# One step of self-attention's row maxima done earlier, in a one-core decoder-layer kernel

## The chip, the core and the metric

The kernel runs on one core of a Trainium2 chip. A core has TensorE (matmuls, PE in the profile), VectorE (DVE), ScalarE (ACT), GpSimd (POOL) and a queue, SyncE (SP), that here issues every DMA. The engines run side by side; each takes its own instructions strictly in order and waits on semaphores for the others. The metric is the time on the device in microseconds. Before the change it is 2247.81 us, the median of 3 runs (2246.93 to 2250.27).

## What is computed

One post-norm decoder layer on 32 sequences of 256 tokens with 256 features, all in float32:

```python
x = layernorm(x + self_attention(x))          # causal, 16 heads of 16, with biases
x = layernorm(x + cross_attention(x, ctx))    # ctx: 77 tokens, 16 heads of 64, no mask, no bias
x = layernorm(x + ffn(x))                     # [x, -x] -> 1024 -> 1024 -> 256, weights +1 or -1, relu * 2

scores = einsum('bhqd,bhkd->bhqk', q, k) * scale
attn = softmax(where(causal, scores, -inf), axis=-1)
```

Softmax subtracts a row's maximum before it exponentiates. That maximum is what this change moves.

## The kernel before

A first part (the first 230 us or so) splits all weights into a high and a low half for TensorE and works out cross-attention's keys and values for all sequences. Then `attention(i, ...)` runs once for each of the 32 sequences ("images", index `i`; one call is a "turn" below). It is written out five times over, once for each engine; each text is the order of that engine, and semaphores named after their writer (`a_` ScalarE, `d_` VectorE, `pe_` TensorE, `g_` GpSimd) tie them together. Three images are in work at once: turn `i` does the attention of image `i`, the feed-forward layers 0 and 1 of image `f = i - 1`, and layer 2 of image `g = i - 2`. It also prepares self-attention of image `i + 1` (`more` is false only in the last turn). Turns 0, 1 and 31 stand outside the hardware loop.

Self-attention scores are computed twice. *By query* (`scores_by_query(i, n)`, two matmuls, lines 1255 and 1256, for the head pair `n` of 0 to 7): these serve only for the row maxima, which VectorE takes with `self_max(i, n)` (line 852, four instructions and four reads of the accumulator for a pair, `d_mx` counts four). All eight pairs use the same two banks of PSUM, 2 and 3, so the scores of pair `n` wait until `d_mx` has reached `4 n`. *By key* (`scores_by_key`, line 1267): these have the negated maximum as one more row of the stacked queries and go through the exponential. Between them `transposed_max(i, half)` (line 1317) turns the maxima of eight heads, ScalarE negates them (line 604) and a DMA writes them into the stacked queries `q_st` (`stack_max`).

The stacked queries `q_st` and block-diagonal keys `k_bd` of image `i + 1` are assembled by DMAs in turn `i`: SyncE issues them after ScalarE's copy of the second half of the self-attention output (`output_packed(i, 1)`, then `query_stacks_end`, lines 348 and 352, and `key_stacks`, lines 359 and 363, then the store of image `g`, line 403). Six copies of 128 KB go into `k_bd`, each adds 16 to `k_stacked`, 96 a turn:

```python
pe.wait_ge(d_v, nth(i + 1, 1, 1))
pe.wait_ge(q_stacked, nth(i + 1, 112, 112))
pe.wait_ge(k_stacked, nth(i + 1, 96, 96))
next_scores(0)
```

The feed-forward matmuls serve as filling. `layer1_until(f, q0, q1)` issues the quarters `q0` to `q1 - 1` of layer 1 (four matmuls each, lines 1231 and 1232, 32 quarters a turn), `filler2(0..3)` eight matmuls of layer 2 each (lines 1242 and 1243), `filler0` those of layer 0 (line 1214).

The stretch around the change, in the order of TensorE: the output projection of self-attention (line 1200), layer-1 quarters 8 to 15, the transposes of the normalised x1 (line 1180, wait for `d_x1`), quarters 16 and 17, the cross queries (`cross_queries(i, 0..3)`, twelve matmuls each, line 1191), the cross scores (`cross_scores(i, 0..7)`, four matmuls each, line 1339), the transposes of the cross probabilities (line 1357) and the cross output (line 1373). Beside it ScalarE copies the high half of x1's transposes (line 694), VectorE takes the remainder (line 958, `d_x1t`), which the third part of cross queries 0 waits for; VectorE takes the minimum of the (negated) cross scores (line 891), ScalarE the exponential (line 624, `a_e2`), GpSimd scales, and both halves of the transposed probabilities are taken by ScalarE (line 633) and VectorE (line 909). VectorE also normalises x1 (line 832).

Of the kernel before, what the change touches and what calls it, by code (L numbers as in the profile page):

```python
# [25 lines left out]
def decoder_layer(nc, x, ctx, w_qkv, b_qkv, w_proj, b_proj, w_q, w_k, w_v, w_o, k0, k1, k2, s0, s1, s2, out):  # L26
# [26 lines left out]
    with ExitStack() as stack:  # L53
# [718 lines left out]
        def _(dve):  # L772
# [56 lines left out]
            def layer_norm_apply(n, dst, y, done, i):  # L829
                dve.wait_ge(g_rs[n], nth(i, 1, 1))  # L830
                for b in range(TB):
                    dve.tensor_scalar(dst[:, b, :], y[:, b, :], mv[:, n, b, 0:1], rstd[:, n, b:b + 1],  # L832
                                      ALU.subtract, ALU.mult).then_inc(done, 1)
# [7 lines left out]
            def self_max(i, n, bank=2):  # L841

                dve.wait_ge(pe_sq, nth(i, NP, n + 1))
                for e in range(2):
                    h = 2 * n + e
                    for b in range(TB):
                        k = 2 * h + b
                        width = (b + 1) * P
                        if not (isinstance(i, int) and i == 0 and k < 4):
                            dve.wait_ge(d_mx, nth(i, 2 * H, k - 3))  # L850
                        dve.sem_inc(passed_dve, 1)
                        dve.tensor_tensor_reduce(out=junk[:, e, b * P:b * P + width],  # L852
                                                 in0=ps[:, bank + b, e * width:(e + 1) * width],
                                                 in1=causal[:, (1 - b) * P:], scale=1.0, scalar=LOWEST,
                                                 op0=ALU.add, op1=ALU.max, accum_out=row_max[:, b, h:h + 1])\
                           .then_inc(d_mx, 1)
# [57 lines left out]
            def attention(i, first, f, g, more=True):  # L914
                if not first:
                    self_max(i, 6)
                    self_max(i, 7)
# [38 lines left out]
                layer_norm_apply(0, x1, x1, d_x1, i)  # L956
                dve.wait_ge(a_x1t, nth(i, 1, 1))
# [4 lines left out]
                if more:  # L962
                    self_max(i + 1, 0)
                cross_low(i, 0)
                cross_low(i, 1)
                if more:
                    self_max(i + 1, 1)
# [25 lines left out]
                if more:  # L993
                    self_max(i + 1, 2)
                cross_probs_low(i, 1, 0)
                cross_probs_low(i, 1, 1)
                if more:
                    self_max(i + 1, 3)
# [3 lines left out]
                if more:  # L1002
                    self_max(i + 1, 4)
# [7 lines left out]
                if more:  # L1011
                    self_max(i + 1, 5)
# [103 lines left out]
        def _(pe):  # L1116
# [271 lines left out]
            def attention(i, f, g, more=True):  # L1388
# [13 lines left out]
                if f is not None:  # L1402
                    scores_by_query(i, 6)
# [3 lines left out]
                if f is not None:  # L1407
                    scores_by_query(i, 7)
                scores_by_key(i, 3)
                filler2(2)  # L1410
                transposed_max(i, 1)
                if more:
                    transposed_inputs(i + 1)
                filler2(3)
                values(i, 0)
# [34 lines left out]
                layer1_until(f, Z_PJ, Z_LN)  # L1450
                pe.wait_ge(d_x1, nth(i, 2, 2))
# [8 lines left out]

                cross_queries(i, 0)
                if more:
                    pe.wait_ge(d_v, nth(i + 1, 1, 1))
                    pe.wait_ge(q_stacked, nth(i + 1, 112, 112))
                    pe.wait_ge(k_stacked, nth(i + 1, 96, 96))
                next_scores(0)
# [3 lines left out]
                next_scores(1)  # L1470
# [4 lines left out]
                next_scores(2)  # L1475
# [3 lines left out]
                layer1_until(f, Z_XT, 20)  # L1479
# [3 lines left out]
                layer1_until(f, 20, 22)  # L1483
# [6 lines left out]
                next_scores(3)  # L1490
                layer1_until(f, 22, 24)
# [3 lines left out]
                next_scores(4)  # L1495
# [4 lines left out]
                next_scores(5)  # L1500
# [86 lines left out]
```

## Time and profile before

| | |
|---|---|
| median of 3 runs | 2247.81 us |
| the profiled execution | 2247.81 us, of it 2246.1 us span |
| TensorE busy | 2123.1 us, 95% |
| VectorE busy | 1490.1 us, 66% |
| ScalarE busy | 1123.2 us, 50% |
| GpSimd busy | 690.4 us, 31% |
| mean granted TensorE clock | 0.987 |
| DMA | 196.58 MB, 40.0% of the 16 engines' span |

A busy share is the share of the span in which at least one instruction of the engine is under way; matmuls overlap, so a row's duration is longer than the distance to the next. The distance of the starts is the better measure of TensorE's pace. Where TensorE stood still, the time in square brackets at the end of a row of the timeline says for how long and for whom. A turn of the loop takes 61.5 us.

### The profile page before, as it was taken

To read this page: it belongs to the slowest core of one execution; us is meant where nothing else is said; L and a number is where in the kernel's file an instruction comes from. 1 tells how busy PE (TensorE), PEld (TensorE's weight loads), DVE (VectorE), ACT (ScalarE), POOL (GpSimd) and SP (SyncE) were. 2 spreads that over 40 slices of the span, in tenths; PEclk is the share of its full clock that TensorE was granted. 3 is DMA by queue.
4 is the path that set the end of the run, shared out by engine and by line. 5 is a ranking of instruction groups with operands and counts; after the bars stand their busy time and mean duration, and the time that the engine had idled before them with its cause. 6 is when DMAs were issued, how large, how long until landed. Compare 5 with 4: busy or idle time off the path is not lost.

```text
span 2246.1 us, 54585 instructions
## 1 busy us (share of the span) xinstructions
PE 2123.1 (95%) x18572; PEld 1867.3 (83%) x18572; DVE 1490.1 (66%) x4548; ACT 1123.2 (50%) x2568; POOL 690.4 (31%) x847
## 2 busy tenths in 40 slices
PE   7998789999999999999999999999999999999997
PEld 6887578888888888888888888888888888888886
DVE  5454367667776766676677767766776677767663
ACT  5544345554555544555545555544555445555442
POOL 2000223333333333333333333333233333333331
PEclk9999799999999999999999999999999999999999
DMA  8898532233333333332333333333322333333310
GB/s 256 286 298 216 130 72 63 63 65 71 70 51 72 75 75 75 75 66 64 63 66 75 53 64 75 75 75 75 71 65 62 66 71 67 52 74 75 75 43 10
DMA packets 205156, 196.58 MB, mean 88 GB/s; under 512 B 50130, under 2 KB 184306, under 8 KB 205042
## 3 DMA queue, kind: packets, MB, share of 16 engines
q1 hardware_dynamic: 205108, 195.94, 40.0%
q8 instruction: 30, 0.49, 0.1%
q14 instruction: 18, 0.15, 0.0%
HBM read 69.37 MB, written 58.87 MB: 57 GB/s over the span
## 4 chain that ended last, share of the span: by engine, by line
PE 65%; DVE 19%; issue 7%; ACT 4%; POOL 1%; DMA 1%; SPq 1%; DVEq 1%; POOLq 0%
PE ps L1191 13%; PE ps L1373 10%; PE ps L1339 6%; DVE q L879 5%; PE ps L1267 3%; PE ps L1282 3%; PE ps L1214 3%; PE ps L1172 3%; PE ps L1357 2%; PE ps L1200 2%; PE ps L1141 2%; PE ps L1180 2%; PE ps L1231 2%; PE ps L1232 2%; PE ps L1155 2%
## 5 line engine op out<-in xcount | busy, mean ns | idle before, releaser
L1231 PE MATMUL ps<-r_h,w 128*128 128x256 f16 x2048 | 461.9, 273 | 2.1 <-DVE r_l L838 2.1
L1232 PE MATMUL ps<-r_l,w 128*128 128x256 f16 x2048 | 460.6, 273 | 0.0
L852 DVE CUSTOM_DVE_ANT_0 junk<-ps,causal 128x128 bf16<-128x128 f32 (+1 forms) x1024 | 330.8, 356 | 150.7 <-PE ps L1256 140.5
L498 POOL TENSOR_SCALAR_AFFINE_SELECT probs<-probs 128x512 f32<-128x512 f32 x256 | 163.4, 638 | 466.7 <-ACT probs L649 465.1
L624 ACT ACTIVATE p2r<-ps,low 128x77 f32<-128x77 f32 x1024 | 242.3, 340 | 43.9 <-DVE low L891 43.2
L512 POOL TENSOR_TENSOR p<-p2r,inv 128x308 f32<-128x308 f32 x256 | 199.2, 778 | 200.8 <-DVE inv L902 199.4
L1373 PE MATMUL ps<-vo_h,p2t 128*128 128x256 f32 (+1 forms) x1280 | 239.4, 290 | 8.0 <-DVE p2t L909 8.0
L649 ACT ACTIVATE probs<-ps 128x768 f32<-128x768 f32 x256 | 204.2, 812 | 84.2 <-PE ps L1267 83.9
L587 ACT ACTIVATE r_h<-ps 128x512 f16<-128x512 f32 x256 | 151.7, 592 | 162.6 <-PE ps L1232 139.9
L522 POOL TENSOR_SCALAR var_eps<-mv 128x2 f32<-128x2 f32 x96 | 20.9, 217 | 686.2 <-DVE mv L827 686.2
L1231 PEld LDWEIGHTS ps<-r_h,w 128*128 128x128 f16 x2048 | 199.9, 98 | 36.4 <-issue 9.7
L1232 PEld LDWEIGHTS ps<-r_l,w 128*128 128x128 f16 x2048 | 200.6, 98 | 22.5
L1373 PEld LDWEIGHTS ps<-vo_h,p2t 128*128 128x128 f32 (+1 forms) x1280 | 188.0, 191 | 20.2 <-issue 16.5
L838 DVE SCALAR_TENSOR_TENSOR r_l<-ps,r_h 128x512 f16<-128x512 f32 x256 | 175.1, 684 | 42.1 <-ACT r_h L587 38.6
L506 POOL TENSOR_TENSOR vo_l<-vo,vo_h 128x1024 fp32r<-128x1024 f32 (+1 forms) x96 | 190.4, 2015 | 29.7 <-DVE x L832 29.7
L1267 PE MATMUL ps<-q_st,k_bd 128*128 128x256 f32 x1024 | 163.1, 292 | 6.6 <-DMA q_st<-neg_max 5.9
L633 ACT ACTIVATE p2t<-ps 128x512 fp32r<-128x512 f32 (+1 forms) x192 | 98.5, 530 | 123.4 <-PE ps L1357 123.4
L1339 PE MATMUL ps<-k_bd,q 128*128 128x154 f32 x1024 | 155.3, 294 | 0.5 <-ACT p2r L624 0.5
L909 DVE TENSOR_TENSOR p2t<-ps,p2t 128x512 fp32r<-128x512 f32 (+1 forms) x192 | 112.6, 600 | 56.0 <-ACT p2t L633 54.1
L1267 PEld LDWEIGHTS ps<-q_st,k_bd 128*128 128x128 f32 x1024 | 138.6, 192 | 10.9 <-DMA q_st<-neg_max 4.5
L891 DVE TENSOR_REDUCE low<-ps 128x4 f32<-128x308 f32 x256 | 121.4, 474 | 37.0 <-PE ps L1339 35.2
L866 DVE SCALAR_TENSOR_TENSOR p2t<-ps,bias_qk,p2t 128x256 fp32r<-128x256 f32 x128 | 56.1, 480 | 134.8 <-ACT p2t L597 134.8
(145 smaller groups left out, 4881.6 us busy)
## 6 DMA issues: line engine op xcount, KB each, us to landing
vo_scratch<-vo_out SPq DMA_DIRECT2D x80, 448.0 KB, 4.6
vo<-vo_scratch SPq DMA_DIRECT2D x64, 512.0 KB
q_st<-p2t SPq DMA_DIRECT2D x192, 128.0 KB
k_bd<-p2t SPq DMA_DIRECT2D x192, 128.0 KB, 6.7
q<-q SPq DMA_DIRECT2D x128, 128.0 KB, 2.1
k_bd<-k_scratch SPq DMA_DIRECT2D x64, 154.0 KB, 3.5
x_in<-in_x SPq DMA_DIRECT2D x32, 256.0 KB, 2.7
out<-y SPq DMA_DIRECT2D x32, 256.0 KB, 6.7
```

What stands on the lines that cost most here:

```text
L506: pool.tensor_tensor(vo_l[0:rows, n0:n1, :], vo[0:rows, n0:n1, :], vo_h[0:rows, n0:n1, :].bitcast(F32), ALU.subtract).then_inc(g_vo, 1)
L512: pool.tensor_tensor(unit_probs(t), raw, inv.unsqueeze(3).to_broadcast([P, TB, 2, SK]), ALU.mult)\
L624: last = act.activation(p2r[:, t % 4, j, :], ps[:, score_bank(t), j * SK:(j + 1) * SK], ACT.Exp, bias=low2[:, t, j:j + 1], scale=-1.0)
L649: act.activation(pr[:, n % 4, :, :], ps[:, b:b + 2, P:512], ACT.Exp, scale=SELF_SCALE).then_inc(a_p, 1)
L838: dve.scalar_tensor_tensor(r_l[:, 2 * u:2 * u + 2, :], ps[:, bank, :].rearrange("p (a t) -> p a t", a=2), 0.0, r_h[:, 2 * u:2 * u + 2, :], ...
L852: dve.tensor_tensor_reduce(out=junk[:, e, b * P:b * P + width], in0=ps[:, bank + b, e * width:(e + 1) * width], in1=causal[:, (1 - b) * P: ...
L1191: last = pe.matmul(dst, w[:, kk, cols], a[:, kk, :], start=kk == 0 and n == 0, stop=kk == KD - 1 and n == 2)
L1231: pe.matmul(dst, w1[:, kk, m * P:(m + 1) * P], r0_h[:, kk, :], start=kk == 0, stop=False)
L1232: last = pe.matmul(dst, w1[:, kk, m * P:(m + 1) * P], r0_l[:, kk, :], start=False, stop=kk == KF - 1)
L1267: last = pe.matmul(ps[:, 4 + 2 * (n % 2) + e, (1 - kb) * S:(2 - kb) * S], k_bd[:, n, e, kb * P:(kb + 1) * P], q_st[:, n, :], start=True, s ...
L1339: last = pe.matmul(ps[:, score_bank(t), b * 2 * SK:(b + 1) * 2 * SK], q2[:, t, b * P:(b + 1) * P], k2_bd[:, t, :], start=True, stop=True)
L1373: last = pe.matmul(ps[:, 6, b * D:(b + 1) * D], p[0:rows, at, b * P:(b + 1) * P], w[0:rows, at, :], start=g == 0 and n == 0 and k == 0 and ...
```

## The change

VectorE and TensorE handle the pairs of the next image one place earlier, all eight. `self_max(i + 1, 0)` now comes right after the first layer norm is applied, ahead of the remainder of x1's transposes; each later place takes the pair after the one that it had; and at the head of a turn only pair 7 is left of 6 and 7. On TensorE the scores of pair 0, with the three waits shown above, move ahead of the transposes of x1, the scores of pair 1 ahead of cross queries 0, and so on. Besides, two quarters of layer 1 no longer stand between cross scores 6 and 7 and three instead of two stand ahead of the cross output; and at the head of a turn the transposes of the maxima and of the next input go ahead of the third part of layer 2, the first values ahead of the fourth.

```diff
@@ VectorE, attention
                 if not first:
-                    self_max(i, 6)
                     self_max(i, 7)
...
                 layer_norm_apply(0, x1, x1, d_x1, i)
+                if more:
+                    self_max(i + 1, 0)
                 dve.wait_ge(a_x1t, nth(i, 1, 1))
                 dve.tensor_tensor(xt_l[:].rearrange("p a b -> p (a b)"), ps[:, 4, :],
                                   xt_h[:].rearrange("p a b -> p (a b)").bitcast(F32), ALU.subtract).then_inc(d_x1t, 1)
                 if not first:
                     relu_low(1, r1_h, r1_l, a_r1, d_r1, f, 1)
                 if more:
-                    self_max(i + 1, 0)
+                    self_max(i + 1, 1)
                 cross_low(i, 0)
                 cross_low(i, 1)
                 if more:
-                    self_max(i + 1, 1)
+                    self_max(i + 1, 2)
...
@@ TensorE, attention
                 scores_by_key(i, 1)
                 if f is not None:
-                    scores_by_query(i, 6)
+                    scores_by_query(i, 7)
                 filler2(0)
                 scores_by_key(i, 2)
                 filler2(1)
-                if f is not None:
-                    scores_by_query(i, 7)
                 scores_by_key(i, 3)
+                transposed_max(i, 1)
+                if more:
+                    transposed_inputs(i + 1)
                 filler2(2)
-                transposed_max(i, 1)
-                if more:
-                    transposed_inputs(i + 1)
+                values(i, 0)
                 filler2(3)
-                values(i, 0)
...
                 layer1_until(f, Z_PJ, Z_LN)
+                if more:
+                    pe.wait_ge(d_v, nth(i + 1, 1, 1))
+                    pe.wait_ge(q_stacked, nth(i + 1, 112, 112))
+                    pe.wait_ge(k_stacked, nth(i + 1, 96, 96))
+                    scores_by_query(i + 1, 0)
                 pe.wait_ge(d_x1, nth(i, 2, 2))
                 transposes(x1, 4, i, pe_x1t)
                 layer1_until(f, Z_LN, Z_XT)
...
+                next_scores(1)
                 cross_queries(i, 0)
-                if more:
-                    pe.wait_ge(d_v, nth(i + 1, 1, 1))
-                    pe.wait_ge(q_stacked, nth(i + 1, 112, 112))
-                    pe.wait_ge(k_stacked, nth(i + 1, 96, 96))
-                next_scores(0)
                 cross_queries(i, 1)
                 cross_scores(i, 0, f)
                 cross_scores(i, 1, f)
-                next_scores(1)
+                next_scores(2)
                 cross_queries(i, 2)
...
                 cross_scores(i, 6, f)
-                layer1_until(f, Z_XT, 20)
                 cross_scores(i, 7, f)
                 cross_transposes(i, 0, 0)
                 cross_transposes(i, 0, 1)
-                layer1_until(f, 20, 22)
+                layer1_until(f, Z_XT, 21)
                 cross_output(i, 0, 0)
...
-                next_scores(3)
-                layer1_until(f, 22, 24)
+                next_scores(4)
+                layer1_until(f, 21, 24)
```

TensorE's order around x1's transposes, before. This is the copy of turn 0, where no layer-1 rows stand between; in every other turn eight stand behind the transposes. `ps<-ident,x` are the transposes of x1, `k_bd,q_st` the scores by query, in brackets the semaphores that a row waits for.

```order
L1200 MATMUL ps<-wp_h,o_l 128x256 x2
L1180 MATMUL ps<-ident,x 128x128 [waits d_x1]
L1180 MATMUL ps<-ident,x 128x128 x3
L1191 MATMUL ps<-xt_h,wq_h 128x256 [waits k2_loaded,a_x1t]
L1191 MATMUL ps<-xt_h,wq_h 128x256
L1191 MATMUL ps<-xt_h,wq_l 128x256 x2
L1191 MATMUL ps<-xt_l,wq_h 128x256 [waits d_x1t]
L1191 MATMUL ps<-xt_l,wq_h 128x256
L1191 MATMUL ps<-xt_h,wq_h 128x256 x2
L1191 MATMUL ps<-xt_h,wq_l 128x256 x2
L1191 MATMUL ps<-xt_l,wq_h 128x256 x2
L1255 MATMUL ps<-k_bd,q_st 128x256 [waits k_stacked,q_stacked,d_v]
```

The same place of the changed kernel (its lines are one higher here):

```order
L1201 MATMUL ps<-wp_h,o_l 128x256 x2
L1256 MATMUL ps<-k_bd,q_st 128x256 [waits k_stacked,q_stacked,d_v]
L1257 MATMUL ps<-k_bd,q_st 128x512
L1181 MATMUL ps<-ident,x 128x128 [waits d_x1]
L1181 MATMUL ps<-ident,x 128x128 x3
L1256 MATMUL ps<-k_bd,q_st 128x256 [waits d_mx,k2_loaded,a_x1t]
L1257 MATMUL ps<-k_bd,q_st 128x512
L1192 MATMUL ps<-xt_h,wq_h 128x256 x2
L1192 MATMUL ps<-xt_h,wq_l 128x256 x2
L1192 MATMUL ps<-xt_l,wq_h 128x256 [waits d_x1t]
```

The scores with the waits for the stacks stood behind the twelve matmuls of cross queries 0 and now stand ahead of x1's transposes; a second pair, which waits for the maxima, stands behind these.

VectorE at the same place, before, in turn 1. `xt_l` is the remainder of x1's transposes, `junk,row_max` a maximum over a block of scores.

```order
L832 TENSOR_SCALAR x<-x,mv,rstd 128x256 [waits g_rs0]
L832 TENSOR_SCALAR x<-x,mv,rstd 128x256
L958 TENSOR_TENSOR xt_l<-ps,xt_h 128x512 [waits a_x1t]
L838 SCALAR_TENSOR_TENSOR r_l<-ps,r_h 128x512 [waits a_r1]
L852 ISA junk,row_max<-ps,causal 128x128 [waits pe_sq,d_mx]
L852 ISA row_max 128x1
```

And in the changed kernel:

```order
L832 TENSOR_SCALAR x<-x,mv,rstd 128x256
L852 ISA junk,row_max<-ps,causal 128x128 [waits pe_sq,d_mx]
L852 ISA row_max 128x1
L852 ISA junk,row_max<-ps,causal 128x256 [waits d_mx]
L852 ISA row_max 128x1
L852 ISA junk,row_max<-ps,causal 128x128 [waits d_mx]
L852 ISA row_max 128x1
L852 ISA junk,row_max<-ps,causal 128x256 [waits d_mx]
L852 ISA row_max 128x1
L959 TENSOR_TENSOR xt_l<-ps,xt_h 128x512 [waits a_x1t]
L838 SCALAR_TENSOR_TENSOR r_l<-ps,r_h 128x512 [waits a_r1]
```

The four maxima of pair 0 now stand between the layer norm and the remainder.

TensorE at the head of turn 1 (no layer-2 rows there yet), before. `q_st,k_bd` are the scores by key, `ident,row_max` the transposes of the maxima.

```order
L1267 MATMUL ps<-q_st,k_bd 128x256 x7
L1255 MATMUL ps<-k_bd,q_st 128x256 [waits d_mx]
L1256 MATMUL ps<-k_bd,q_st 128x512
L1267 MATMUL ps<-q_st,k_bd 128x256 [waits a_p]
L1267 MATMUL ps<-q_st,k_bd 128x256 x3
L1255 MATMUL ps<-k_bd,q_st 128x256 [waits d_mx]
L1256 MATMUL ps<-k_bd,q_st 128x512
L1267 MATMUL ps<-q_st,k_bd 128x256 [waits a_p]
L1267 MATMUL ps<-q_st,k_bd 128x256 x3
L1317 MATMUL ps<-ident,row_max 8x128 [waits d_mx]
```

And in the changed kernel:

```order
L1268 MATMUL ps<-q_st,k_bd 128x256 x7
L1256 MATMUL ps<-k_bd,q_st 128x256 [waits d_mx]
L1257 MATMUL ps<-k_bd,q_st 128x512
L1268 MATMUL ps<-q_st,k_bd 128x256 [waits a_p]
L1268 MATMUL ps<-q_st,k_bd 128x256 x3
L1268 MATMUL ps<-q_st,k_bd 128x256 [waits a_p]
L1268 MATMUL ps<-q_st,k_bd 128x256 x3
L1318 MATMUL ps<-ident,row_max 8x128 [waits d_mx]
```

One of the two pairs of scores by query is gone from the head.

## Rows read from the trace of the kernel before

**Rows 1.** The page, busy time of each engine, share, instructions.

```profile
PE 2123.1 (95%) x18572; PEld 1867.3 (83%) x18572; DVE 1490.1 (66%) x4548; ACT 1123.2 (50%) x2568; POOL 690.4 (31%) x847
```

**Rows 2.** Waits of TensorE, 311 to 2130 us: total, times, longest.

```profile
PE ps L1200 <- DVE o_l L886: 24.5, 30, 0.9
PE ps L1180 <- DVE x L832: 10.9, 30, 0.4
```

**Rows 3.** Timeline of TensorE: start, us, line, what, count, [idle before <- whom].

```profile
1011.83 0.27 PE L1232 MATMUL ps<-r_l,w 128*128 128x256 f16 x1
1012.46 0.66 PE L1180 MATMUL ps<-ident,x 128*128 128x128 f32 x4 [0.36 <-DVE x L832]
...
1013.81 0.50 PE L1191 MATMUL ps<-xt_h,wq_h 128*128 128x256 f32 x2
...
1015.57 0.28 PE L1255 MATMUL ps<-k_bd,q_st 128*128 128x256 f32 x1
...
1015.92 0.40 PE L1191 MATMUL ps<-xt_h,wq_h 128*128 128x256 f32 x2
...
1017.33 1.21 PE L1339 MATMUL ps<-k_bd,q 128*128 128x154 f32 x8
...
1018.73 0.40 PE L1191 MATMUL ps<-xt_h,wq_h 128*128 128x256 f32 x2
```

**Rows 4.** Line 363, the last copies into k_bd of that turn.

```profile
L363 SPq DMA_DIRECT2D k_bd<-p2t x2: 608/610/612, 1006.5 to 1007.2; - x2
...
DMA to landing us min/median/max: 7.3/7.3/7.4
```

**Rows 5.** Stretches: length, busy time (count) of each engine, clock, DMA share, GB/s.

```profile
1014.00:1014.50 0.50, 0.50 (x4) 0.34 (x3) 0.50 (x2) 0.24 (x1) 0.50 (x1) 1.00 0.28 96
1014.50:1015.00 0.50, 0.50 (x5) 0.47 (x5) 0.50 (x1) 0.00 (x0) 0.50 (x2) 1.00 0.00 0
```

**Rows 6.** Timeline of VectorE, the same turn.

```profile
1013.79 0.69 DVE L958 TENSOR_TENSOR xt_l<-ps,xt_h 128x512 fp32r<-128x512 f32 x1 [1.38 <-ACT xt_h L694]
...
1016.37 0.29 DVE L852 CUSTOM_DVE_ANT_0 junk<-ps,causal 128x128 bf16<-128x128 f32 x1 [1.30 <-PE ps L1256]
...
1017.59 0.08 DVE L852 DVE_READ_ACCUMULATOR2_ANT row_max<- 128x1 f32 x1
```

**Rows 7.** Timeline of ScalarE and TensorE, cross scores to cross output.

```profile
1024.18 1.96 ACT L624 ACTIVATE p2r<-ps,low 128x77 f32<-128x77 f32 x8 [0.49 <-DVE low L891]
...
1024.51 0.27 PE L1231 MATMUL ps<-r_h,w 128*128 128x256 f16 x1
...
1025.39 0.69 PE L1339 MATMUL ps<-k_bd,q 128*128 128x154 f32 x4
...
1028.02 0.47 PE L1373 MATMUL ps<-vo_h,p2t 128*128 128x256 f32 x2 [0.20 <-DVE p2t L909]
```

**Rows 8.** Timeline of TensorE, head of the next turn.

```profile
1043.27 0.28 PE L1255 MATMUL ps<-k_bd,q_st 128*128 128x256 f32 x1
...
1047.74 0.27 PE L1243 MATMUL ps<-w,r_l 128*128 128x256 f16 x1
1048.33 0.38 PE L1317 MATMUL ps<-ident,row_max 128*8 128x128 f32 x2 [0.32 <-DVE row_max L852]
```

**Rows 9.** Idle times of TensorE in its timeline; stretches after the first.

```profile
240.31 0.66 PE L1180 MATMUL ps<-ident,x_in 128*128 128x128 f32 x4 [2.16 <-DMA x_in<-in_x]
...
2214.47 0.39 PE L1214 MATMUL ps<-x2t_h,w 128*128 128x256 f16 x2 [1.81 <-DVE y L1025]
...
240.00:242.00 2.00, 1.69 (x20) 1.02 (x20) 0.37 (x1) 0.60 (x1) 0.04 (x1) 0.72 0.49 110
242.00:244.00 2.00, 1.94 (x15) 1.56 (x8) 0.32 (x1) 0.00 (x0) 0.00 (x0) 0.50 1.04 227
244.00:246.00 2.00, 0.94 (x7) 0.73 (x6) 0.00 (x0) 0.00 (x0) 0.00 (x0) 0.93 1.01 324
```

**Rows 10.** The page, DMA issues: count, KB each, us to landing.

```profile
q<-q SPq DMA_DIRECT2D x128, 128.0 KB, 2.1
```

More of the change, by code:

```diff
@@ L993, in attention @@
                 if more:
-                    self_max(i + 1, 2)
+                    self_max(i + 1, 3)
                 cross_probs_low(i, 1, 0)
@@ L997, in attention @@
                 if more:
-                    self_max(i + 1, 3)
+                    self_max(i + 1, 4)
                 if not first:
@@ L1002, in attention @@
                 if more:
-                    self_max(i + 1, 4)
+                    self_max(i + 1, 5)
                 if not first:
@@ L1011, in attention @@
                 if more:
-                    self_max(i + 1, 5)
+                    self_max(i + 1, 6)
                 layer_norm_apply(1, x2, x2, d_x2, i)
@@ L1406, in attention @@
                 filler2(1)
-                if f is not None:
-                    scores_by_query(i, 7)
                 scores_by_key(i, 3)
-                filler2(2)
                 transposed_max(i, 1)
@@ L1413, in attention @@
                     transposed_inputs(i + 1)
+                filler2(2)
+                values(i, 0)
                 filler2(3)
-                values(i, 0)
                 if f is not None:
@@ L1474, in attention @@
                 cross_queries(i, 3)
-                next_scores(2)
+                next_scores(3)
                 cross_scores(i, 4, f)
@@ L1494, in attention @@
                 cross_output(i, 1, 1)
-                next_scores(4)
+                next_scores(5)
                 cross_output(i, 1, 2)
@@ L1499, in attention @@
                 layer1_until(f, 24, 28)
-                next_scores(5)
+                next_scores(6)
                 layer1_until(f, 28, 32)
```

## The prediction

> **What bounds the kernel now.** I read the page first: TensorE is busy 95% of the span and no other engine passes 66% [rows 1]. So time is lost or won only where TensorE stands still. Next, the waits of TensorE between 311 and 2130 us, the thirty regular turns of the image loop: it waits there in few places, 30 times each, so the same waits come back in every turn [rows 2]. The largest, 24.5/30 = 0.8 us a turn, is for self-attention's normalised output; the next, 10.9/30 = 0.36 us, for the first layer norm (`d_x1`). Then the timeline of one turn, 1000 to 1061.5 us. TensorE issues its last layer-1 matmul before the norm at 1011.83 and the transposes of x1 at 1012.46, then the cross queries at 1013.81, the first query-major scores of the next image (L1255) at 1015.57, and goes on without a stop [rows 3]. The reader should see that x1's transposes head a chain (ScalarE's copy, VectorE's remainder, the cross queries) on which the rest of the turn hangs, and that the scores did not wait for anything where they stood.
>
> **The change part by part.** The count of matmuls is the same; all is a matter of order and of what stands behind which wait.
>
> *1. The scores of pair 0 and their three waits (`d_v`, `q_stacked`, `k_stacked`) move ahead of the transposes of x1.* They come with the wait for the key stacks. When do these land? The last two copies into `k_bd` are issued at 1006.5 and 1007.2 and land 7.3 us after their issue [rows 4], at 1014.5. A second view agrees: the DMA engines still work from 1014.0 to 1014.5 and do nothing from 1014.5 to 1015.0 [rows 5]. Before, TensorE came to this wait at about 1015.5, a microsecond late, and it was free. Now it comes at 1011.83 plus one matmul of 0.11, that is 1011.94, and stands until the landing. Nothing upstream moves: the copies are issued from a fixed point (ScalarE's copy of the self-attention output), and all that TensorE does between that and the new wait is unchanged, so the wait doesn't shrink as turns follow one another. With 0.1 for the semaphore the scores start at 1014.6, take 1015.92 - 1015.57 = 0.35 [rows 3], and x1's transposes start at 1015.0 instead of 1012.46: 2.5 us late. Queued behind the waiting matmul on TensorE are these transposes, eight layer-1 matmuls and the cross queries, and for them wait ScalarE, VectorE and in the end every cross-attention step.
>
> The Trainium skill, "DMA: Bandwidth & Descriptors", section "Anatomy of one DMA", puts a transfer at about 2.0 us plus its bytes over 436 GB/s. By it a 128 KB copy issued at 1007.2 would be there at about 1009.5 (an estimate from that page), before TensorE comes, and the move would be free. The trace disagrees here with its 7.3 us [rows 4], because this queue has a backlog; the trace decides.
>
> *2. The row maxima of pair 0 (`self_max`) move ahead of VectorE's x1 remainder, and the scores of pair 1 ahead of cross queries 0.* VectorE began the maxima 1016.37 - 1015.57 = 0.80 after the scores began and needed until 1017.67, 1.3 us [rows 3, 6]. Now: 15.4 to 16.7 (I drop the 1000). ScalarE's copy of x1's transposes is ready earlier (15.0 plus the 1.3 that lay between 12.46 and the remainder's start at 13.79 [rows 3, 6] gives 16.3), so the maxima cost the remainder 0.4. TensorE fills 0.9 with the eight layer-1 matmuls and then waits for the maxima (`d_mx`) to issue the scores of pair 1: 16.75 to 17.1. Cross queries 0 start at 17.1, not 13.81. From there: cross queries 0 without a stop 1.41 (as 1 took, 15.92 to 17.33), then cross queries 1, two cross scores and one score pair, 18.73 - 15.92 = 2.81 [rows 3]. Cross queries 2 start at 21.3, not 18.73. **+2.6 us.** Of the 3.3 at cross queries 0, 0.35 comes back as the score pair that is already done and 0.35 as the pauses inside cross queries 0 (1.76 before).
>
> *3. Layer-1 quarters.* Two quarters leave the place between cross scores 6 and 7, and one moves to behind the output of group 0. Eight such matmuls take 25.39 - 24.51 = 0.88 [rows 7]. Cross scores 7 now come too early for the fifth exponential (of the eight at 24.18 to 26.14, the first four) and wait some 0.7. The cross output at 28.02 waited for VectorE's remainder of the transposed probabilities, and that chain barely moves. So it starts where it did with three quarters done instead of four: the fourth, **+0.44 us**, is paid later. Bounds: 0 (if the chain gets earlier by as much) and 0.88 (both quarters lost).
>
> *4. The head of the next turn.* One score pair instead of two: -0.35. The transposes of the maxima now stand before the third part of layer 2. They waited: 48.33 - 47.74 less one matmul, 0.48 [rows 8]. Now the last maxima follow scores that are issued at 43.27, so they end about 43.27 + 0.8 + 1.3 = 45.4, and TensorE comes at about 46.6: no wait. **-0.83 us**, between -0.35 (the wait finds another cause) and -0.9.
>
> VectorE carries the same work in another order; it had gaps for it, but only ahead of the x1 remainder does anything wait for it, and that is in 2. ScalarE's and GpSimd's orders don't change; they move with TensorE. The DMAs are the same, none is moved past another.
>
> *Sum of the order alone:* 2.6 + 0.44 - 0.83 = 2.2 us a turn. There are 31 turns with a next image: 68 us. The profiled execution took 2247.81 us (span 2246.1), and that is also the median of the runs; so **2316 us** if TensorE's clock stays up. Error: the landing by 0.1 us, step 2 by 0.3, steps 3 and 4 by 0.4 together (taken from their bounds), so 2.2 is 1.6 to 2.8 a turn: 2297 to 2335.
>
> *5. The clock.* The new idle time, 1011.94 to 1014.6, is 2.6 us in one piece. In the trace of before TensorE stood still for 2.16 us ahead of 240.31, and the granted clock fell to its lower level, 1.2 GHz: 0.72 in the mean of 240 to 242, 0.50 in 242 to 244, 0.93 in 244 to 246, that is 3.4 us at half speed. An idle time of 1.81 ahead of 2214.47, in dense work, left it at 2.4 GHz [rows 9]. 2.6 us is nearer the first, but with dense matmuls on both sides as with the second. I take a fall in half of the turns. In a low stretch of 3.4 us matmuls take double: at most 1.7 us lost, of which the 0.4 us that TensorE waits for the maxima anyway and some of the x1 chain are free, so 1.0. 31 x 0.5 x 1.0 = 16 us. Bounds: 0, and a fall in every turn with 6.8 us low before it recovers, 31 x 2.9 = 90 us.
>
> The Trainium skill, "TensorE: Matmul & The Clock Gate", section "HAM oscillation — how this bites in real kernels", tells of a matmul loop that waits for a DMA in each pass and so starts each pass throttled. That speaks against this change; it is rival B.
>
> **Forecast: 2247.8 + 68 + 16 = 2332 us**, slower by 3.7%.
>
> **Rivals.**
> *A, the wait without the clock:* 2316 us. For it: the idle time of 1.81; against it: the one of 2.16.
> *B, the clock falls in every turn* for one or two low stretches, 1.0 to 2.9, say 2.1 us: 2316 + 65 = 2381 us. For it: every idle time above 2.1 us in the trace did it (one of them is in [rows 9]). Against: these lay in thinner work.
> *C, faster: the keys are there in time.* The copies q<-q of the same 128 KB land in 2.1 us [rows 10]. With that the keys would land at 1009.3. Then the scores fill the 0.36 us that TensorE idled ahead of x1's transposes, which start at 12.46 as before; the maxima end at 14.05 and delay cross queries 0 to 14.45; cross queries 2 start at 18.67 (14.45 + 1.41 + 2.81), 0.06 early; with steps 3 and 4, 0.45 us a turn won, 14 us: 2234 us. It decides if the keys land within 4.7 us of their issue instead of 7.3. Against: 7.3 in the turn shown, with a store and ten 128 KB copies in one queue [rows 4, 5].
> *D, nothing to be seen:* landing and gains cancel, which needs a landing at about 1012.4.
>
> **Chances.** Forecast 0.50, A 0.25, B 0.15, C 0.05, D 0.03, another small loss 0.02. A difference under 0.2% (4.5 us) can't be told from none. Slower 0.92, within 0.2% 0.03, faster 0.05. The range takes in A with its error and most of B: 2297 to 2388.
>
> **What the new profile would show.** TensorE's waits get a new head: the scores (now L1256) for the DMA k_bd<-p2t, about 31 times, 2.4 to 2.6 us each, some 78 us in all. x1's transposes start 3.1 us after the last layer-1 matmul (0.63 before). A second wait of L1256 for row_max, 0.3 to 0.5 us. The wait of the maxima's transposes is gone; one of L1340 for the exponentials, 0.5 to 0.7, is new. The clock's mean is under 0.987, near 0.976 (31 x 0.5 x 3.4 us more at half speed). Wrong would be: k_bd landing less than 6 us after issue (C), no low stretch after 320 us (A), low stretches in each turn (B), or a turn of under 63 or over 66 us where I have 64.2.

## The result, and the profile after

The changed kernel takes 2339.19 us, the median of 4 runs from 2337.94 to 2342.75; the kernel before took 2248.46 (2246.93 to 2250.27). The ratio is 1.0406 [1.0387, 1.0424], slower by 4.1%. The profiled execution took 2341.51 us, its span 2339.8, and TensorE's mean clock in it was 0.971, against 0.987 before.

The page of the changed kernel: busy times of each engine; the shares of the chain that ended last, by engine; the two groups of matmuls that gained an idle time (instruction, count, busy and mean ns, idle ahead and its releaser); the copies into the key stacks.

```profile
PE 2148.4 (92%) x18572; PEld 1898.8 (81%) x18572; DVE 1492.0 (64%) x4548; ACT 1123.2 (48%) x2568; POOL 688.9 (29%) x847
...
PE 62%; DMA 11%; SPq 9%; DVE 8%; issue 5%; ACT 4%; POOL 1%; DVEq 0%; POOLq 0%; ACTq 0%
...
L1256 PE MATMUL ps<-k_bd,q_st 128*128 128x256 f32 x256 | 92.7, 362 | 89.6 <-DMA k_bd<-p2t 86.6
L1340 PE MATMUL ps<-k_bd,q 128*128 128x154 f32 x1024 | 158.4, 297 | 16.6 <-ACT p2r L624 16.6
...
k_bd<-p2t SPq DMA_DIRECT2D x192, 128.0 KB, 6.6
```

The instruction counts are those of [rows 1]. Of the 94 us by which the span is longer TensorE is busy for 25, with the same matmuls, some of them now at the lower clock, and idle for the rest. A tenth of the chain is now DMA; before, that was 1%.

The waits of TensorE, 311 to 2230 us: total, times, longest.

```profile
PE ps L1256 <- DMA k_bd<-p2t: 74.0, 30, 3.0
PE ps L1201 <- DVE o_l L886: 24.7, 30, 0.9
PE ps L1340 <- ACT p2r L624: 15.8, 30, 0.5
PE ps L1283 <- POOL probs L498: 5.7, 30, 0.2
PE ps L1256 <- DVE row_max L852: 1.3, 4, 0.3
```

Against [rows 2]: the wait for self-attention's output is what it was. The wait of x1's transposes for the norm is gone because TensorE comes to them later. At the top stands the scores' wait for the key stacks, 74.0/30 = 2.5 us a turn (single ones from 2.2 to 3.0).

The timeline of TensorE in a turn without a low clock; it answers to [rows 3] (start, us, line, instruction, count, [idle before <- whom]).

```profile
983.83 0.27 PE L1233 MATMUL ps<-r_l,w 128*128 128x256 f16 x1
986.45 0.38 PE L1256 MATMUL ps<-k_bd,q_st 128*128 128x256 f32 x1 [2.35 <-DMA k_bd<-p2t]
986.67 0.39 PE L1257 MATMUL ps<-k_bd,q_st 128*128 128x512 f32 x1
986.90 0.60 PE L1181 MATMUL ps<-ident,x 128*128 128x128 f32 x4
...
988.71 0.38 PE L1256 MATMUL ps<-k_bd,q_st 128*128 128x256 f32 x1 [0.33 <-DVE row_max L852]
988.93 0.39 PE L1257 MATMUL ps<-k_bd,q_st 128*128 128x512 f32 x1
989.16 0.39 PE L1192 MATMUL ps<-xt_h,wq_h 128*128 128x256 f32 x2
...
993.35 0.40 PE L1192 MATMUL ps<-xt_h,wq_h 128*128 128x256 f32 x2
```

x1's transposes start 986.90 - 983.83 = 3.07 us after the last layer-1 matmul; in [rows 3] it was 1012.46 - 1011.83 = 0.63. Behind them come the scores of pair 1, which wait for VectorE's maxima, and only then cross queries 0 (989.16) and 2 (993.35).

Stretches of a turn with a low clock: length, busy time (count) of TensorE, its weight loads, VectorE, ScalarE and GpSimd, granted clock, DMA share, GB/s.

```profile
855.00:859.00 4.00, 1.42 (x12) 1.02 (x10) 0.73 (x2) 0.00 (x0) 3.06 (x3) 1.00 0.81 113
859.00:861.00 2.00, 2.00 (x13) 1.52 (x12) 1.70 (x9) 1.09 (x2) 2.00 (x2) 0.63 0.00 0
861.00:863.00 2.00, 2.00 (x10) 1.90 (x10) 1.85 (x9) 0.00 (x0) 1.18 (x1) 0.51 0.00 0
863.00:866.00 3.00, 3.00 (x27) 3.00 (x26) 0.59 (x3) 1.20 (x2) 0.00 (x0) 1.00 0.00 0
```

After the idle stretch the granted clock falls to 1.2 GHz for 3.4 us, just when the x1 chain resumes, though the engine is busy all through. From 340 to 2150 us there are 25 such falls in 29 turns. The idle time alone doesn't sort them. A wait that precedes a fall, and one of the four that precede none:

```profile
664.11 0.39 PE L1256 MATMUL ps<-k_bd,q_st 128*128 128x256 f32 x1 [2.21 <-DMA k_bd<-p2t]
...
2020.74 0.39 PE L1256 MATMUL ps<-k_bd,q_st 128*128 128x256 f32 x1 [2.65 <-DMA k_bd<-p2t]
```

The clock fell at 664.98, after the shorter one, and stayed at 2.4 GHz after the longer.

### The profile page after: what moved, and what is told of

Read it like the earlier page. It is cut to its first block, busy times and chain, and to the rows that moved or that the text cites. A ratio compares the mean times of both kernels' runs of the same rounds, so it can differ in the third digit from the quotient of the medians.

```text
span 2339.8 us, 54614 instructions
## 1 busy us (share of the span) xinstructions
PE 2148.4 (92%) x18572; PEld 1898.8 (81%) x18572; DVE 1492.0 (64%) x4548; ACT 1123.2 (48%) x2568; POOL 688.9 (29%) x847
## 4 chain that ended last, share of the span: by engine, by line
PE 62%; DMA 11%; SPq 9%; DVE 8%; issue 5%; ACT 4%; POOL 1%; DVEq 0%; POOLq 0%; ACTq 0%
PE ps L1192 12%; DMA k_bd<-p2t 10%; PE ps L1374 9%; PE ps L1340 5%; PE ps L1268 3%; PE ps L1283 3%; SPq L359 3%; PE ps L1232 3%; PE ps L1233 3%; PE ps L1358 3%; PE ps L1243 3%; PE ps L1173 3%; PE ps L1244 2%; PE ps L1142 2%; PE ps L1257 2%
## 5 line engine op out<-in xcount | busy, mean ns | idle before, releaser
L1232 PE MATMUL ps<-r_h,w 128*128 128x256 f16 x2048 | 474.6, 279 | 2.1 <-DVE r_l L838 2.1
L1233 PE MATMUL ps<-r_l,w 128*128 128x256 f16 x2048 | 474.8, 279 | 0.0
L1256 PE MATMUL ps<-k_bd,q_st 128*128 128x256 f32 x256 | 92.7, 362 | 89.6 <-DMA k_bd<-p2t 86.6
L1340 PEld LDWEIGHTS ps<-k_bd,q 128*128 128x128 f32 x1024 | 141.6, 189 | 25.5 <-ACT p2r L624 24.0
L909 DVE TENSOR_TENSOR p2t<-ps,p2t 128x512 fp32r<-128x512 f32 (+1 forms) x192 | 112.6, 601 | 64.7 <-ACT p2t L633 64.7
```

The costliest lines, as they stand in the source:

```text
L1232: pe.matmul(dst, w1[:, kk, m * P:(m + 1) * P], r0_h[:, kk, :], start=kk == 0, stop=False)
L1233: last = pe.matmul(dst, w1[:, kk, m * P:(m + 1) * P], r0_l[:, kk, :], start=False, stop=kk == KF - 1)
L1340: last = pe.matmul(ps[:, score_bank(t), b * 2 * SK:(b + 1) * 2 * SK], q2[:, t, b * P:(b + 1) * P], k2_bd[:, t, :], start=True, stop=True)
```

## The experiments

Theory T: the loss is the late landing of the keys, which holds x1's transposes and all behind them, with a clock that falls because of the idle time. Rivals: the copies aren't the cause but the maxima put ahead of the remainder; the idle time alone costs and the clock nothing; the moved quarters cost more than forecast. Each kernel below ran beside the kernel before, whose median was 2247.9 to 2248.9 us. Lines are of the changed kernel's TensorE function unless said otherwise.

**wait_only: the kernel before, with the three waits alone moved.**

```diff
                 layer1_until(f, Z_PJ, Z_LN)
+                if more:
+                    pe.wait_ge(d_v, nth(i + 1, 1, 1))
+                    pe.wait_ge(q_stacked, nth(i + 1, 112, 112))
+                    pe.wait_ge(k_stacked, nth(i + 1, 96, 96))
                 pe.wait_ge(d_x1, nth(i, 2, 2))
...
                 cross_queries(i, 0)
-                if more:
-                    pe.wait_ge(d_v, nth(i + 1, 1, 1))
-                    pe.wait_ge(q_stacked, nth(i + 1, 112, 112))
-                    pe.wait_ge(k_stacked, nth(i + 1, 96, 96))
                 next_scores(0)
```

> The kernel before with only the three waits (d_v, q_stacked, k_stacked) moved ahead of x1's transposes, the scores of pair 0 where they were. Theory: x1's transposes start 2.7 to 2.9 us after the last layer-1 matmul instead of 0.63, 2.1 us a turn, and the clock falls in most turns for 1 us more; nothing of it is won back at the head of the turn: 2247.8 + 31 x 2.1 = 2313 us without clock, about 2340 with it. Rival (other waits of the turn absorb part of a late x1, since the turn has 1.9 us of them): 2290 us or less.

Measured: 2349.64 us, ratio 1.0451 [1.0432, 1.0470], mean clock 0.968. Its waits of TensorE, 311 to 2200 us:

```profile
PE ps L1180 <- DMA k_bd<-p2t: 72.6, 29, 3.0
...
PE ps L1317 <- DVE row_max L852: 10.3, 30, 1.0
```

No instruction stands elsewhere than before, and the whole loss is there, 10 us more than in the changed kernel. The place of the wait is enough. What the 10 us are isn't shown: the wait for the last maxima (10.3 us here) is gone in the changed kernel, but this kernel also has a low clock in 28 of its 29 turns instead of 25, and its one turn without took 63.32 us, less than such turns of the changed kernel (63.55).

**keys_half: each copy into the key stacks carries half its rows.** Three times a line like this:

```diff
-                        sp.dma_start(k_bd[r:r + HD, :, e, :].bitcast(F32), qk_h[:, KD + e, :].bitcast(F32)).then_inc(k_stacked, 16)
+                        sp.dma_start(k_bd[r:r + HD // 2, :, e, :].bitcast(F32), qk_h[0:P // 2, KD + e, :].bitcast(F32)).then_inc(k_stacked, 16)
```

> The changed kernel, but each of the six copies into k_bd carries only the lower half of the head dimensions (64 KB instead of 128), so the keys are incomplete and the output is not the layer's. Theory (the late key landing is the whole loss): seven instead of ten 128 KB worth of copies are drained, the keys land before TensorE comes, x1's transposes start 0.63 us after the last layer-1 matmul as before the change, no low clock after 320 us, a turn of about 61.1 us, 2230 to 2245 us in all. Rival (the order itself costs: maxima ahead of the remainder, quarters moved): the wait goes but a turn stays above 62 us, over 2265 us.

Measured: 2302.91 us, 1.0239 [1.0222, 1.0256]. A miss of 60 us: TensorE still waited for these copies, 56.8 us in 30 turns, 1.9 instead of 2.5 a turn. The halved bytes did not halve the time, and two stretches while they run show the pace (columns as above, DMA share next to last):

```profile
1160.00:1161.00 1.00, 1.00 (x11) 0.87 (x10) 0.69 (x1) 0.91 (x2) 0.00 (x0) 1.00 0.59 67
...
1162.00:1163.00 1.00, 1.00 (x12) 0.90 (x10) 0.69 (x2) 0.00 (x0) 0.60 (x2) 1.00 0.56 50
```

The share of the DMA engines in them is 0.56 to 0.59; in the changed kernel it is 1.18 while its copies run. A copy over half the partitions ran at half the share, for nearly as long. So this kernel did not take the cost away; the next does. The clock fell in 11 of its 29 turns.

**keys_tiny: the same lines, each copy with one row of the stack (8 KB).**

```diff
-                        sp.dma_start(k_bd[r:r + HD, :, e, :].bitcast(F32), qk_h[:, KD + e, :].bitcast(F32)).then_inc(k_stacked, 16)
+                        sp.dma_start(k_bd[r:r + 1, :, e, :].bitcast(F32), qk_h[0:NP, KD + e, :].bitcast(F32)).then_inc(k_stacked, 16)
```

> The changed kernel, but each of the six copies into k_bd carries 8 partitions (8 KB instead of 128), so the keys are nearly all missing and the output is not the layer's. The DMAs, their order and their semaphores stay. Theory (only the late landing makes the change slow; half of each copy didn't do because such a copy ran on half of the DMA engines): the keys land 2 to 3 us after the last issue, before TensorE comes; x1's transposes start 0.63 us after the last layer-1 matmul; cross queries 0 2.0 us after them; a turn of 60.9 to 61.2 us and no low clock after 320 us: 2228 to 2240 us, faster than the kernel before. Rival (the order itself costs): no wait for the keys, yet a turn over 61.8 us, over 2257 us.

Measured: 2222.52 us, 0.9885 [0.9870, 0.9900]. Its waits of TensorE, 311 to 2130 us, are these and no others:

```profile
PE ps L1201 <- DVE o_l L886: 24.1, 30, 0.9
PE ps L1340 <- ACT p2r L624: 15.9, 30, 0.5
PE ps L1283 <- POOL probs L498: 5.8, 30, 0.2
```

The same order of instructions, with the keys in time, is 117 us faster than the changed kernel and 25 us faster than the one before. The late landing, with what it does to the clock, is the whole loss; the rest of the change is a gain in the regular turns (60.93 us instead of 61.52). Of the 25 us these are 17. Some 7 more lie ahead of them, where the first regular turn ends its layer-1 part at 327.73 instead of 335.17, and most of these belong to the small copies and not to the change. The first wait for the keys, before the change and here:

```profile
203.87 0.55 PE L1255 MATMUL ps<-k_bd,q_st 128*128 128x256 f32 x1 [6.13 <-DMA k_bd<-p2t]
...
201.20 0.35 PE L1256 MATMUL ps<-k_bd,q_st 128*128 128x256 f32 x1 [0.45 <-DMA k_bd<-p2t]
```

In the changed kernel that wait is 6.2 us. The maxima ahead of the remainder can't be the cause of the loss: they stand there here too.

**busy_wait: the changed kernel, with 16 unread matmuls in the idle time.**

```diff
                 layer1_until(f, Z_PJ, Z_LN)
+                pe.wait_ge(d_x1, nth(i, 2, 2))
+                if more and f is not None:
+                    for _ in range(16):
+                        pe.matmul(ps[:, 4, 0:S], w1[:, 0, 0:P], r0_h[:, 0, :], start=True, stop=True)
                 if more:
```

> The changed kernel with 16 matmuls (128x256, f16, 0.11 us each, 1.75 us) that nobody reads, into the bank that x1's transposes overwrite, between the wait for x1 and the wait for the keys, in every turn but the first. They fill idle time only. Theory (the low clock costs about 1.2 us in each of the 25 turns that have it): the clock stays at its upper level from 320 us on, every turn takes about 63.55 us, 2305 to 2315 us. Rival 1 (the low stretch lies in time that the x1 chain needs anyway): clock up, but still 2335 us or more. Rival 2: the matmuls delay the scores: over 2345 us.

Measured: 2314.43 us, 1.0290 [1.0273, 1.0307], mean clock 0.990, no low stretch from 320 to 2300 us. TensorE still comes to the keys too early (0.3 us in 20 turns); only the engine isn't idle. So the clock's part of the loss is 2339.2 - 2314.4 = 24.8 us, and the order and its wait make 66. The 24.8 is rather a lower bound: a turn here takes 63.7 us, 0.1 to 0.2 more than the changed kernel's turns without a low clock.

**busy_few: 6 such matmuls right behind the last layer-1 quarter,** which leaves 1.7 to 2.0 us idle in most turns.

```diff
                 layer1_until(f, Z_PJ, Z_LN)
+                pe.wait_ge(d_y1, nth(i, 1, 1))
+                if more and f is not None:
+                    for _ in range(6):
+                        pe.matmul(ps[:, 4, 0:S], w1[:, 0, 0:P], r0_h[:, 0, :], start=True, stop=True)
```

> The changed kernel with only 6 unread matmuls (0.65 us) right behind the last layer-1 matmul, so that about 2.0 us of idle time in one piece are left before the keys land. Theory (what counts is how long TensorE idles in one piece; keys_half with about 2.1 us had low clock in a third of its turns): low clock in 0 to 10 turns, 2312 to 2327 us. Rival (the total of the idle times around x1's transposes counts, and that hardly changes in its later part): low clock in 20 or more turns, 2333 us or more.

Measured: 2324.33 us, 1.0326 [1.0306, 1.0345], mean clock 0.980. The clock fell in 15 turns after 320 us. The timeline at the wait of two turns, and the stretches behind each:

```profile
851.63 0.38 PE L1256 MATMUL ps<-k_bd,q_st 128*128 128x256 f32 x1 [1.83 <-DMA k_bd<-p2t]
...
980.02 0.39 PE L1256 MATMUL ps<-k_bd,q_st 128*128 128x256 f32 x1 [1.87 <-DMA k_bd<-p2t]
...
855.00:857.00 2.00, 2.00 (x16) 2.00 (x14) 1.38 (x9) 0.04 (x1) 0.51 (x1) 0.76 0.00 0
...
981.00:983.00 2.00, 1.67 (x14) 1.27 (x13) 1.99 (x10) 1.09 (x2) 2.00 (x2) 1.00 0.00 0
983.00:986.00 3.00, 3.00 (x28) 3.00 (x27) 1.54 (x9) 0.86 (x2) 0.89 (x1) 1.00 0.00 0
```

The low stretch, whose end is the 0.76, came after an idle time of 1.83 us; after one of 1.87 two turns later the clock stayed at 2.4 GHz. The length of the idle time alone doesn't decide it. The number of falls stands between none (busy_wait) and 25 (the changed kernel), and so does the time.

**pair0_back: the front of the change undone.** The scores and maxima of pair 0 go back behind cross queries 0, with pairs 1 and 2 behind them (VectorE's order moved alike, not shown).

```diff
                 layer1_until(f, Z_PJ, Z_LN)
-                if more:
-                    pe.wait_ge(d_v, nth(i + 1, 1, 1))
-                    pe.wait_ge(q_stacked, nth(i + 1, 112, 112))
-                    pe.wait_ge(k_stacked, nth(i + 1, 96, 96))
-                    scores_by_query(i + 1, 0)
                 pe.wait_ge(d_x1, nth(i, 2, 2))
...
-                next_scores(1)
                 cross_queries(i, 0)
+                if more:
...
+                next_scores(0)
                 cross_queries(i, 1)
...
-                next_scores(2)
+                next_scores(1)
                 cross_queries(i, 2)
+                next_scores(2)
```

> The changed kernel with its front undone: scores and maxima of pairs 0 and 1 stand where they stood before the change, pair 2 is fitted in behind cross queries 2 (its maxima between the third reciprocal and the fifth minimum on VectorE); quarters and head of the turn stay changed. Theory: no wait for the keys, no low clock; the head gives its 0.9 us a turn, the quarters cost 0.4, and the maxima of pair 2 delay the chain of the exponentials by 0.3 to 0.8: a turn of 61.3 to 61.9 us, 2240 to 2260 us. Rival (the head gives nothing by itself): over 2265 us.

Measured: 2344.23 us, 1.0423 [1.0405, 1.0440]. A miss, and no clean undo. x1's transposes are back at 0.64 us after the last layer-1 matmul and cross queries 0 at 1.34 after them, as before; but three pairs now share two places, and the scores wait for the maxima. Timeline, and the stretches behind it:

```profile
1316.75 0.39 PE L1256 MATMUL ps<-k_bd,q_st 128*128 128x256 f32 x1 [0.28 <-DVE row_max L852]
1321.69 0.38 PE L1256 MATMUL ps<-k_bd,q_st 128*128 128x256 f32 x1 [1.86 <-DVE row_max L852]
...
1322.00:1324.00 2.00, 2.00 (x10) 1.96 (x9) 0.66 (x2) 0.15 (x1) 0.00 (x0) 0.56 0.00 0
1324.00:1326.00 2.00, 2.00 (x11) 2.00 (x10) 1.90 (x7) 1.79 (x8) 0.75 (x1) 0.59 0.00 0
```

Two waits make 2.1 us a turn, and from 544 us on the clock falls in every turn. So it puts another wait in the place of the one it takes away, and decides nothing between T and its rivals; it shows that another stall of some 2 us costs as much.

**busy_quarters: busy_wait, with the layer-1 quarters at their old places.**

```diff
                 cross_scores(i, 6, f)
+                layer1_until(f, Z_XT, 20)
                 cross_scores(i, 7, f)
...
-                layer1_until(f, Z_XT, 21)
+                layer1_until(f, 20, 22)
                 cross_output(i, 0, 0)
...
-                layer1_until(f, 21, 24)
+                layer1_until(f, 22, 24)
```

> busy_wait (the changed kernel with 16 unread matmuls in the idle time, clock always up, 2314.4 us) with the layer-1 quarters put back where they stood before the change: two between cross scores 6 and 7, two ahead of the cross output, two behind it. Theory: cross scores 7 no longer wait for the exponential, the cross output waits 0.2 to 0.35 us again, and a turn gets 0.35 to 0.44 us shorter: 2300 to 2304 us. Rival (the quarters are neutral): within 3 us of 2314.

Measured: 2309.77 us, 1.0267 [1.0251, 1.0283], 4.7 us under busy_wait, by medians that alone hardly part (its interval overlaps busy_wait's). The traces say more: from x1's transposes to the next a regular turn takes 63.47 us on average here and 63.72 in busy_wait. So the quarters at their new places do cost, 0.25 us a turn, less than I expected. The profiled execution here came to its first regular turn 3.6 us later than busy_wait's, which hides half of the gain.

**keys_sooner: the changed kernel, with two of the six copies issued ahead of the store of the packed output** (in the DMA queue's function; `key_stacks_high` issues copies c0 to c1 of the first four).

```diff
                     query_stacks_begin(i + 1)
+                    key_stacks_high(i + 1, 0, 2)
                 output_packed(i, 1)
...
                     query_stacks_end(i + 1)
-                    key_stacks(i + 1)
+                    key_stacks(i + 1, 2)
```

> The changed kernel, complete, with two of the six copies into k_bd issued by SyncE ahead of the second half of the self-attention output instead of behind it, in a pause of 1.5 us of that queue. The DMA engines are half idle there. Theory (the landing is set by the backlog of ten 128 KB copies, about 1.1 us each): two copies fewer in the backlog, the keys land 2 us earlier, 0.4 to 0.8 us after the last layer-1 matmul, TensorE waits under 0.4 us, no low clock, a turn of 61.0 to 61.4 us, 2226 to 2240 us, faster than the kernel before. Rival (the two copies delay the packed output behind them on the same engines): the wait for the self-attention output grows from 0.8 us by 0.5 or more a turn, over 2245 us.

Measured: 2282.28 us, 1.0158 [1.0144, 1.0172], mean clock 0.989. Its waits of TensorE, 311 to 2130 us:

```profile
PE ps L1206 <- DVE o_l L891: 39.5, 29, 2.1
PE ps L1261 <- DMA k_bd<-p2t: 26.6, 28, 1.2
```

Both sides were right in part. The scores start 0.9 to 1.5 us after the last layer-1 matmul instead of 2.5 to 2.9, the wait for them falls from 2.5 to 1.0 us a turn, and the clock stays up: 57 us won. But the packed output (line 334), which stands behind the two copies in the queue, landed 4.0 and 4.1 us after its issue in two turns, instead of 2.1, though it was issued no later in the turn, and the wait for self-attention's output grows from 0.8 to 1.4 us a turn. What was pulled ahead in the full queue pushed another transfer back. Still 1.6% slower than before.

**sooner_quarters: keys_sooner with the quarters at their old places** (both diffs as above).

> keys_sooner with the layer-1 quarters back where they stood before the change. busy_quarters gained 0.2 us a turn by that (4.7 us, inside its error). Theory: the same here, 3 to 8 us less than keys_sooner. Rival: no difference.

Measured: 2275.97 us, 1.0126 [1.0110, 1.0141], 6.3 us under keys_sooner. A regular turn takes 62.33 us instead of 62.70, 0.37 less; again the first one comes later, by 2.9 us.

**pair7_early: the kernel before, with the scores of pair 7 in the middle of a part of layer 2.** It aims at what the head of the turn wins in the change, without its earlier pairs, and no wait for the stacks moves.

```diff
-                filler2(1)
+                half2(1, 0)
                 if f is not None:
                     scores_by_query(i, 7)
+                half2(1, 1)
                 scores_by_key(i, 3)
```

> The kernel before with one move: at the head of a turn the scores of pair 7 are issued in the middle of the second part of layer 2 (behind four of its eight matmuls) instead of behind it. Theory (the head's gain needs no earlier pair at all, only 0.44 us more lead for the last maxima): the transposes of the maxima no longer wait, 0.4 to 0.5 us a turn, a turn of about 61.05 us, 2233 to 2237 us, faster by 0.6%. Rival (the wait comes back elsewhere, in the scores themselves or in the self-attention output): within 4 us of the kernel before.

Measured: 2234.99 us, 0.9939 [0.9926, 0.9953]. A complete kernel, faster than both. The wait of the maxima's transposes [rows 8] is gone and no other took its place: a turn is 61.1 us instead of 61.52.

## Why the prediction was right, and where its terms were off

The forecast was 2332 us in 2297 to 2388, slower; 2339.2 was measured, 7 us above. The cause was the one named, and its numbers can be followed step by step. That the total came so near is in part luck: the order was put at 68 us and is 63, the clock at 16 and is 25 to 29, and the two misses have opposite signs. Of the four turns at full clock, from x1's transposes to the next, three take 63.55 us (the fourth 63.85) against 61.52: +2.03, where the sum said 2.2.

*Step 1, the wait.* Forecast 2.5 us late. Measured 3.07 - 0.63 = 2.44. The last copies took, from line 363 of the changed kernel:

```profile
L363 SPq DMA_DIRECT2D k_bd<-p2t x2: 609/609/609, 978.5 to 979.2; - x2
...
DMA to landing us min/median/max: 7.1/7.2/7.3
```

This is the 7.3 of [rows 4]: nothing upstream had moved, so the landing stayed and the wait was the landing minus TensorE's arrival. The backlog is the ten 128 KB copies; the store that the prediction counts with them is issued behind them. Rival C needed a landing within 4.7 us. With the copies shrunk (keys_tiny) C's mechanism came true, a turn 0.59 us shorter where C said 0.45. A copy of this size took 7.2 us behind others in its queue, and 2.1 as the packed output, issued ahead of them [rows 10]. The prediction's estimate of a landing at 1009.5 rests on the Trainium skill, "DMA: Bandwidth & Descriptors", section "Anatomy of one DMA", which gives its sum for DMAs that GpSimd issues; these are issued by SyncE, and the trace, with 7.2 us, differs from it.

*Step 2, maxima ahead of the remainder.* Cross queries 2 come 993.35 - 983.83 = 9.52 us after the last layer-1 matmul, 1018.73 - 1011.83 = 6.90 before [rows 3]: +2.62, forecast 2.6. The wait for the maxima, forecast 0.3 to 0.5, is 0.33 in the four turns at full clock and gone in the others, where the low clock stretches the matmuls ahead of it. VectorE's timeline shows the order that the sum used, the last maximum and then the remainder:

```profile
988.57 0.08 DVE L852 DVE_READ_ACCUMULATOR2_ANT row_max<- 128x1 f32 x1
988.57 0.69 DVE L959 TENSOR_TENSOR xt_l<-ps,xt_h 128x512 fp32r<-128x512 f32 x1
```

*Step 3, the quarters.* From cross scores 4 to the cross output the stretch is 0.09 us shorter with one quarter of 0.44 fewer in it: +0.35, forecast 0.44. The new wait for the fifth exponential is 0.52, forecast 0.7. Put back, the quarters give 0.25 us a turn in busy_quarters and 0.37 in sooner_quarters, so as the price of their place the term was somewhat too large. Of what the old places win, some goes into other waits: that for the keys grows from 6.1 us in busy_wait to 7.5 in busy_quarters, and the output's wait for the remainder of the probabilities is back with 5.4.

*Step 4, the head.* From the head's first scores by key to the last layer-1 matmul ahead of the norm, in the changed kernel and before:

```profile
1017.14 1.19 PE L1268 MATMUL ps<-q_st,k_bd 128*128 128x256 f32 x8
...
1047.36 0.27 PE L1233 MATMUL ps<-r_l,w 128*128 128x256 f16 x1
...
1042.24 1.19 PE L1267 MATMUL ps<-q_st,k_bd 128*128 128x256 f32 x8
...
1073.35 0.27 PE L1232 MATMUL ps<-r_l,w 128*128 128x256 f16 x1
```

That is 30.22 us instead of 31.11: -0.89, forecast -0.83. pair7_early won 0.42 of it alone, by the wait, with both score pairs still in the head. Steps 2 to 4 make 2.62 + 0.35 - 0.89 = 2.08, where the turn grew by 2.03.

*Step 5, the clock.* This is the term that was mis-sized. Forecast: a fall in half the turns at 1.0 us, 16 us. Measured: turns with a low stretch are 64.71 us on average, 1.1 to 1.2 over those without, and there are 25 of them in 29 turns: 27 to 29 us; busy_wait puts the whole at 24.8. The price of one fall was nearly right, the number of falls was not.

Two readings of the trace of before, on which the half and rival B leaned, don't hold. Not every idle time above 2.1 us was followed by a fall, and one of 1.84 was. And the 1.81 us of [rows 9] did not lie in dense work:

```profile
20.57 0.64 PE L1155 MATMUL ps<-ct_h,wv_h 128*128 128x448 f32 x2 [2.74 <-DVE v2t_l L806]
302.95 0.56 PE L1267 MATMUL ps<-q_st,k_bd 128*128 128x256 f32 x1 [1.84 <-DMA q_st<-neg_max]
...
18.00:21.00 3.00, 0.43 (x2) 0.45 (x3) 3.00 (x4) 2.09 (x3) 0.00 (x0) 1.00 1.02 289
21.00:30.00 9.00, 9.00 (x77) 7.74 (x76) 5.24 (x6) 4.23 (x6) 0.00 (x0) 1.00 0.76 244
302.00:303.00 1.00, 0.04 (x1) 0.07 (x1) 0.97 (x8) 0.00 (x0) 0.56 (x2) 0.66 0.10 28
2212.00:2216.00 4.00, 2.19 (x21) 1.80 (x19) 2.10 (x6) 1.04 (x2) 0.22 (x1) 1.00 0.00 0
2216.00:2220.00 4.00, 2.23 (x20) 1.58 (x17) 2.06 (x5) 1.34 (x3) 0.71 (x1) 1.00 0.19 66
```

After 2.74 us of idle time the clock stayed up; it fell in that of 1.84; and around 2214 TensorE was busy for little more than half of the time. So these rows gave no order by length, and a fall in half the turns was a guess between them. The idle times here are 2.2 to 3.0 us; busy_few and pair0_back fell after 1.83 and 1.86. Rival B had the count nearly right and its price of 2.1 us wrong; rival A missed by 23 us. The Trainium skill, "TensorE: Matmul & The Clock Gate", section "HAM oscillation — how this bites in real kernels", tells of a loop that waits for a DMA in each pass and starts each pass throttled. The trace agrees in kind: in 25 of 29 turns the clock fell within about a microsecond of the start of x1's transposes.

The sum with measured sizes: 31 x 2.03 = 63 us for the order and 25 to 29 for the clock, 88 to 92, against 2339.2 - 2248.5 = 91 between the medians and 94 between the two profiled executions.

## What to carry to other kernels

Before an instruction is moved ahead of others on its engine, read when its latest input lands, not how seldom it waited where it stood: an input that was free by one microsecond became a wait of 2.5 for everything behind it. Here moving the order's fillers was worth 0.25 to 0.4 us a turn; try each part alone, as the 0.6% gain (pair7_early) was hidden in a change that lost 4%. When an idle time of some 2 us recurs in each turn of a matmul loop, price the clock with it, and collect every idle time of the trace with what the clock did, not one for each side. If the wait can't go, unread matmuls in it can give the clock back (25 us here).

## What the runs showed of the hardware

- The last of ten 128 KB copies in one queue, with the DMA engines' share at 1.18, landed 7.2 us after issue; a copy of the same size issued ahead of them in 2.1. Copies over half the partitions ran at a share of 0.56 to 0.59 and shortened TensorE's wait only from 2.5 to 1.9 us (keys_half): halving the rows and bytes bought little here.
- The clock fell after idle times of 1.83 and 1.86 us in dense work (busy_few, and pair0_back behind another 0.28 us some 3 us earlier). In other turns of busy_few it stayed up after 1.83 to 1.97 us, and in the changed kernel after 2.65. What decides between them stays open.
- In the changed kernel, wait_only and pair0_back, whose orders differ, turns with a fall last 64.7, 64.9 and 64.9 us on average, and where such turns follow one another their low stretches come 64.8 to 64.9 us apart. So order and clock aren't quite separate terms: where the clock falls in each turn, 0.2 us won in the order may not show. Why the three agree wasn't settled.
